# Low-rank layer of a fused two-layer kernel: chunk order 0, 1, 2, 3 in place of 0, 2, 1, 3

**Trace summary.** How to read it: one execution, slowest core, us unless ns; L and a number is a source line. 1 busy time by engine, 2 the same in 40 slices (tenths; PEclk the granted TensorE clock), 3 DMA queues, 4 the chain that set the end, 5 groups by cost and what they waited for, 6 DMA issues and landing times. The chain is left out here.

```text
span 1044.4 us, 18136 instructions
## 1 busy us (share of the span) xinstructions
PE 926.0 (89%) x6702; PEld 465.0 (45%) x6702; DVE 703.4 (67%) x1537; ACT 585.1 (56%) x1118; POOL 229.1 (22%) x515
## 2 busy tenths in 40 slices
PE   5237999999999999889999788995899999999898
PEld 3212333333327776556777444553333333333554
DVE  7978999998415655666474384446989999841542
ACT  2334777878746665223767423343368788884332
POOL 4551333222110012410010140113022222221100
PEclk9655999999979999999999899997599999998999
DMA  4151112100011000000000100005211110000000
GB/s 106 53 159 32 33 33 94 32 3 3 2 35 77 1 1 1 2 1 1 1 2 1 47 11 20 1 1 173 69 34 32 33 33 2 3 2 1 1 21 20
DMA packets 23871, 30.68 MB, mean 29 GB/s; under 512 B 5840, under 2 KB 16464, under 8 KB 23504
## 3 DMA queue, kind: packets, MB, share of 16 engines
q1 hardware_dynamic: 23784, 29.54, 9.6%
HBM read 21.79 MB, written 7.34 MB: 28 GB/s over the span
## 5 line engine op out<-in xcount | busy, mean ns | idle before, releaser
L1389 DVE TENSOR_REDUCE negmax<-side_ps 128x2 f32<-128x1024 f32 (+3 forms) x256 | 286.0, 1169 | 26.9 <-PE side_ps L1277 26.1
L1462 ACT ACTIVATE probs<-score_ps 128x512 f32<-128x512 f32 (+2 forms) x360 | 177.3, 566 | 49.5 <-PE score_ps L1312 47.9
L1462 ACT ACTIVATE probs_lent<-score_ps 128x512 f32<-128x512 f32 (+2 forms) x280 | 140.4, 573 | 61.5 <-PE score_ps L1312 60.7
L1312 PE MATMUL score_ps<-q_stack,k_stack 54*128 54x512 bf16 (+3 forms) x768 | 168.1, 350 | 5.7 <-ACT probs_lent L1462 2.0
L1277 PE MATMUL side_ps<-k_stack,q_stack 54*128 54x512 bf16 (+3 forms) x768 | 136.3, 364 | 7.3 <-DVE negmax L1389 6.5
L1973 DVE SCALAR_TENSOR_TENSOR x<-banks,share,x 128x128 f32<-128x128 f32 x256 | 71.9, 345 | 75.0 <-PE banks L1924 74.1
L1924 PEld LDWEIGHTS banks<-w_moe,square 128*128 128x128 f32 x768 | 100.4, 191 | 46.5 <-issue 41.3
L1924 PE MATMUL banks<-w_moe,square 128*128 128x128 f32 x768 | 101.6, 275 | 0.8 <-DVE x L1973 0.4
L1909 PE MATMUL banks<-xT_first,w_moe 128*128 128x512 f32 x192 | 99.7, 605 | 0.0
L1312 PEld LDWEIGHTS score_ps<-q_stack,k_stack 54*128 54x128 bf16 x768 | 54.2, 96 | 94.3 <-ACT probs L1462 38.7
L1335 PE MATMUL sums_ps<-probs,v_tok 128*9 128x512 f32 (+3 forms) x848 | 91.7, 513 | 1.0 <-ACT sums L1452 0.8
(11 more groups left out here) (279 smaller groups left out, 1371.4 us busy)
## 6 DMA issues: line engine op xcount, KB each, us to landing
parts_rot<-probs_lent SPq DMA_DIRECT2D x4, 768.0 KB, 3.7
q_stack<-rows SPq DMA_DIRECT2D x192, 2.0 KB
parts_ali<-probs_lent SPq DMA_DIRECT2D x4, 768.0 KB, 3.9
w_pair<-w_pair SPq DMA_DIRECT2D x1, 2561.0 KB, 8.7
w_moe<-w_moe SPq DMA_DIRECT2D x1, 1540.0 KB, 6.7
q_stack<-parts_rot SPq DMA_DIRECT2D x16, 96.0 KB
k_stack<-parts_rot SPq DMA_DIRECT2D x16, 96.0 KB
q_stack<-parts_ali SPq DMA_DIRECT2D x16, 96.0 KB
```

The costliest lines, as they stand in the source:

```text
L1312: last = pe.matmul(score_slot(m)[:, at:at + b - a], k_stack[own(s), first + kt * P:first + (kt + 1) * P], q_stack[own(s), first + a:first ...
L1389: last = dve.tensor_reduce(negmax[:, :, pair, first:first + step * (len(segments) - 1) + 1:step], bank[:, :, 0:len(segments) * n_keys * P] ...
L1462: act.activation(probs_of(g, i)[:, j, 0:w], score_slot(m)[:, 0:w], ACT.Exp).then_inc(exp_done.sem, 1)
```

**Old kernel.**

| what | value |
|---|---|
| median of 3 runs | 1052.87 us (1047.44 to 1053.01) |
| profiled execution, its own time | 1046.96 us |
| its span | 1044.4 us |
| mean granted TensorE clock | 0.922 |
| store of a chunk's parts (768 KB in four), median from issue to landing | 3.9 us |
| PE busy over the span | 926.0 us (89%) |
| DVE, ACT, POOL busy | 703.4 us (67%), 585.1 us (56%), 229.1 us (22%) |
| stretch 600 to 620 us (recurrence, first norms) | PE busy 15.49 of 20, DVE 17.53 |
| stretch 620 to 640 us (routing, first low-rank products) | PE busy 16.48 of 20, DVE 11.34 |
| stretch 640 to 700 us (low-rank layer) | PE busy 59.41 of 60, DVE 27.10 |
| stretch 700 to 710 us (first projections) | PE busy 6.43 of 10, DVE 6.22 |
| stretch 710 to 722 us (last projections) | PE busy 8.31 of 12, DVE 4.96 |

**Reference program.**

```python
# recurrence over the sequence axis of (n, b, d): here n is the batch of 2, so two steps
feat = x @ W_in; V, Q, Fg = split(feat, 3)          # gelu, gelu, sigmoid
lam = lb + (1 - lb) * Fg;  K = 1 - lam
S = lam_t * S + k_t * v_t;  o_t = q_t . S           # per 2x2 head
x = x + o @ W_out
# top-2 low-rank layer ("LoRA"), 8 experts of rank 16, hidden width 512
p = softmax(ln(x) @ gate_w.T + gate_b)              # top 2 picks per token
h = relu(ln(x) @ wi.T + bi + B_e (A_e ln(x)))       # for each of the two picks e
x = x + gate * ((h_1 + h_2) @ wo.T + bo)
# then q, k, v = ln(x) @ w_attn.T for attention with ALiBi, 16 heads of 8, per batch
```

**Change tried.**

`SLOTS` becomes the plain order, so places and chunks are the same. The vector engine's queue at the start is put in another order: stats of chunk 1 come behind the second half's multiplications and its first add, and chunk 0 is scaled between the stats of chunks 1 and 2. At the end PE turns the last chunk behind the projection of chunk 2 in place of ahead of it; ACT's copy and DVE's scaling of the last chunk move in the same way.

```diff
--- before.py
+++ after.py
@@ -1595,7 +1595,7 @@
 PAIRED = CHUNK // BATCH
 HALF_CW = CW // BATCH
 ROUTE_TILES = TILES // 2
-SLOTS = (0, 2, 1, 3)
+SLOTS = (0, 1, 2, 3)
 IN_ORDER = [list(range(CHUNK * c, CHUNK * (c + 1))) for c in range(CHUNKS)]
 TILE_OF = [[b * SEQ_TILES + PAIRED * c + r for b in range(BATCH) for r in range(PAIRED)] for c in range(CHUNKS)]
 
@@ -3114,7 +3114,7 @@
                 if c < 2:
                     pe.wait_ge(lora.second_relu.sem, lora.second_relu.at(ALL - 2 + 2 * c))
                     pe.wait_ge(lora.side_used.sem, lora.side_used.at(2 + 2 * CHUNKS))
-                if c == 2:
+                if c == LAST:
                     second.turn(pe, LAST)
                 second.wait_xT(pe, SLOTS.index(c))
                 operands.project(pe, c)
@@ -3159,15 +3159,17 @@
             for h in range(HALVES):
                 rec.products_dve(dve, h)
             rec.times_dve(dve, 0)
-            for b in range(BATCH):
-                rec.add_dve(dve, 0, b)
-                first.stats(dve, b)
+            rec.add_dve(dve, 0, 0)
+            first.stats(dve, 0)
+            rec.add_dve(dve, 0, 1)
             rec.times_dve(dve, 1)
-            for c in (0, 1):
-                first.scale(dve, c)
-            for b in range(BATCH):
-                rec.add_dve(dve, 1, b)
-                first.stats(dve, 2 + b)
+            rec.add_dve(dve, 1, 0)
+            first.stats(dve, 1)
+            first.scale(dve, 0)
+            first.stats(dve, 2)
+            first.scale(dve, 1)
+            rec.add_dve(dve, 1, 1)
+            first.stats(dve, 3)
             dve.wait_ge(*loaded)
             lora.route_scores(dve, 0)
             first.scale(dve, 2)
@@ -3199,9 +3201,9 @@
             second.stats(dve, LAST)
             for c in (0, 1):
                 operands.rest_of(dve, c)
+            operands.rest_of(dve, 2)
             second.scale(dve, LAST)
-            for c in (2, LAST):
-                operands.rest_of(dve, c)
+            operands.rest_of(dve, LAST)
 
         @block.gpsimd
         def _(pool):
```

**After the run.** The edit cost 0.71% of the run time.

| | before | after |
|---|---|---|
| median | 1050.81 us (20 runs, 1038.28 to 1054.34) | 1057.25 us (20 runs, 1049.09 to 1059.71) |
| ratio, with 95% interval | 1 | 1.0071 [1.0047, 1.0095] |
| profiled execution: time, span, granted clock | 1046.96, 1044.4, 0.922 | 1057.36, 1055.6, 0.914 |

The account below looks back on a forecast made before the run. PE was taken to bound the layer, with waits deciding only its start and end; +2.6 us at the start and +2.2 us at the end gave near +5 us, so 1057.5 us, range 1051.5 to 1062.5 us.

Parts of the forecast that it names:

- What acts: Whole layer: PE busy 59.41 of 60 us keeps its products, so the change acts only at the layer's start and end.
- The start: Layer start: first logits need chunk 1 and begin at 623.3 us against 620.67 us, +2.6 us.
- the scaling of chunk 1: Layer start: chunk 1's add at about 616 us, its scaling from 620.7 to 621.8 us, logits 1.5 us behind.
- The end: Stage end: last scaling near 714 us, not 708.75 us, behind chunk 0's store and chunk 2's rests; about +2.2 us.
- The step that failed: Stage end: scaling to last copy, 10.5 us, loses chunk 2's projection (3 us); copy near 721.5 us against 719.25 us.
- what follows the logits: Behind the logits: base products, low-rank products and picks, a serial chain through one bank, move along by +2.6 us.
- The other side: Both ends: chunk 1 almost as early, chunk 2's projection in the gap saves 3 us; about 1050 us; faster by over 0.5%: 0.09.
- the sum of 5 us: Whole kernel: +2.6 us at the start and +2.2 us at the end, near +5 us, so 1057.5 us.

**Why the prediction was right in its time and sign, and where two of its steps missed.**

The prediction was 1057.5 us, slower by about 5 us, and the kernel measured 1057.25 us, with a ratio to before of 1.0071 [1.0047, 1.0095].

The main cause is that both ends of the low-rank stage, where TensorE isn't the limit, have a longer chain of waits: 2.56 us at the start and 3.38 us at the end, 5.9 us together in the traces. With TensorE's gaps filled in both kernels by products that nobody reads, 4.4 us of the 6.9 us between their means stay.

1. What acts: the prediction said that the layer itself keeps its products and that only the ends matter. That held. Between the first product with the picks and the first projection, the kernel with all gaps of PE (TensorE) filled took 69.70 us in the new order and 69.72 us in the old. Without the filling the two traces differ there, which point 5 takes up.

2. The start. It was priced at 2.6 us: chunk 1's tokens come from the second half of the recurrence, and the first logits now need them. Measured: the logits come 18.08 us behind the first sums product, against 15.52 us, a difference of 2.56 us. It is 18.08 us in each of the three kernels with the new start and unfilled gaps (17.6 us in the two with filled ones), and 15.5 us in each of three with the old start. Two small misses nearly cancelled: with the 0.4 us by which the trace after is ahead put back, the scaling of chunk 1 ended 0.5 us sooner than forecast, and the logits followed 1.9 us behind it, not 1.5 us. The new start with the old end took 1055.13 us against 1051.05 us, ratio 1.0045 [1.0022, 1.0069]: most of the loss.

3. The end. The prediction had the mechanism right: DVE (VectorE) begins the last scaling only behind chunk 2's rests (its share in splitting q and k), whose slot waits for the store of chunk 0. It put the scaling 5.25 us later. Counted from the first projection it came 12.71 us behind, against 7.70 us, so 5.01 us later. With only the last scaling and its copy put ahead again, the time from the first projection to the attention fell from 23.32 to 20.29 us (19.94 us before), and the kernel from 1057.25 to 1053.19 us (by the means from 1056.20 to 1053.02 us).
   What missed is the size: +2.2 us was forecast, +3.38 us measured. The step that failed is that without chunk 2's projection the last copy would follow 7.5 us behind the last scaling (10.5 less 3 us). It took 9.20 us (723.35 to 732.55 us). Timeline of before:

   ```profile
   711.37 1.12 PE L1724 MATMUL turn_ps<-const,normed 128*128 128x128 f32 x4 [4.93 <-DVE normed L1713]
   ...
   712.27 3.01 PE L2971 MATMUL banks<-xT,ali 128*128 128x512 f32 x4
   ...
   716.01 1.88 PE L2971 MATMUL banks<-xT,ali 128*128 128x512 f32 x4
   ```

   From scaling to last copy it had been 10.50 us; chunk 2's projection, now out of the way, had taken 3.74 us of that (712.27 to 716.01 us), not 3; but three terms came on top. PE must now wait for the turned chunk's copy to SBUF, which had run beside chunk 2's projection: 1.79 us from the turn to the projection against 0.90 us. PE had idled for 7.6 us, and the last q and k products ran at a granted clock of 0.55 (728.0 to 731.5 us), 3.52 us against 1.88 us; before, it was chunk 2's that came first behind the gap, with 3.01 us. So the last copy came 4.54 us behind their start, against 3.24 us. The scaling itself took 0.25 us longer. 10.50 - 3.74 + 0.89 + 1.30 + 0.25 = 9.20 us. The last copy is thus 5.01 - 1.30 = 3.71 us later, and the attention 3.38 us: it no longer waits for its load, and begins 1.41 us behind the start of that copy, against 1.74 us.

4. The clock, which the sum left out at the start: what follows the logits was to move along unchanged. In the profiled execution of the kernel after, the logits lasted 3.55 against 2.01 us and the first product with the picks came 5.76 us later, 3.2 us beyond the chain. The granted clock was 0.67 in 620 to 640 us against 0.91. It went down behind gaps of PE of 1.8 and 1.7 us ahead of two turns, where PE had had one of 0.8 us. The Trainium skill (TensorE: Matmul & The Clock Gate, What's actually happening) says that the default state is throttled and activity releases it. The trace agrees: with those gaps filled by products that nobody reads, the clock held until the logits, which lasted 1.92 us, and the kernel took 1052.93 us against 1057.25 us.
   But this is not the main cause of the difference. The old start meets the lower clock as well: with the old start and the end alone changed, the first product with the picks came 2.33 us later than before and the logits lasted 2.91 us, against 2.01 us. With all gaps filled the kernel before fell by 5.6 us (1051.32 to 1045.71 us), the kernel after by 7.0 us (1057.25 to 1050.24 us); by the means the falls are 3.0 and 5.6 us. The two filled kernels stay 4.4 us apart by their means (95% interval 3.1 to 5.6 us), near the 5.4 us of their chains (logits 2.10 us, end 3.29 us; their traces differ by 1.70 us more, in products that ran at a lower clock behind the logits), where the unfilled ones are 6.9 us apart (4.4 to 9.5 us). So some 2.5 us of the difference may be the gaps and the clock behind them; the intervals are too wide to be sure of that share.

5. The layer's 4.2 us. The two traces also differ by 66.37 against 70.60 us within the layer, with a granted clock of 0.77 in 640 to 660 us while PE was busy without a pause (0.50 and busy 5.00 of 5 us at 650 to 655 us), against 1.00 before. The kernel before with filled gaps had it too (69.72 us), and the new start with the old end did not (66.38 us), so the new order neither is needed for it nor forces it. Its cause is open, and so is whether the new order meets it more often; that it came with every execution of the one and none of the other fits the timed difference of 6.4 us badly, as 5.9 and 4.2 us would make 10.1 us. The clock of the whole kernel varies without any edit: of 35 executions of the kernel before, the 10 under 1047 us had a mean granted clock of 0.920 to 0.930, the 23 over 1049 us one of 0.914 to 0.920. The stretch is a large part of why the traces stand 10.4 us apart where the medians stand 6.4 us apart.

6. The other side. The strongest way to a faster kernel was that chunk 2's projection in PE's gap would shorten the end by its 3 us, to about 1050 us. It wins nothing even with the queues put right: the attention then waits 2.87 us for its load of the first two chunks' parts, and the stretch stays at 20.29 us. The time of the new end alone, 1050.61 us against 1051.05 us, ratio 1.0009 [0.9977, 1.0042], can't settle the price of the end by itself; the trace of that kernel (23.97 us) and the run with the last scaling put ahead again carry it.

That the forecast fell so close to the measured median owes something to luck: it started from the 1052.87 us of three runs, where 20 runs gave 1050.81 us, and the sum of 5 us was 1.4 us (by the medians) to 1.9 us (by the means) too small.

**What to carry to other kernels.**

The order of chunks through a layer should follow the order in which their inputs are finished: the first routing waits for the later of its two chunks, and the layer behind it is a serial chain. Here a wait of 2.56 us more made the kernel with the new start alone 4.1 us slower by the medians, 4.7 us by the means. When work is moved into an engine's gap, look at the queues of the other engines: the item that ends the stage must not stand behind one that waits for a store, and a copy that was hidden behind the moved product comes to light. And judge by distances between marks in both traces, not by spans: here 4.2 us of the 10.4 us lay in a stretch that the timed runs don't bear out.

**What the runs showed of the hardware.**

- PE at half clock while busy: 650 to 655 us of the kernel after had PE busy for 5.00 of 5 us at a granted clock of 0.50. Both kernels with filled gaps had 0.83 over 20 us of unbroken work. A busy PE is thus no proof of a full clock.
- Extra products whose results nobody reads can pay: six of 384 columns in PE's gaps brought the kernel after from 1057.25 to 1052.93 us, ten, on another chip, brought it to 1050.24 us, and six brought the kernel before from 1051.32 to 1045.71 us (ratio 0.9961 [0.9936, 0.9986]). They narrowed the spread but did not lower its fastest time: with them 12 executions lay between 1045.05 and 1050.01 us, without them 23 lay between 1037.84 and 1054.01 us.
- The last scaling (four tiles, DVE) took 2.82 us in the kernel after, while POOL's low parts ran beside it from 723.56 us; the scaling of chunk 1, four tiles of the same size, took 1.11 us at 619.78 us, beside POOL's small steps. The Trainium skill (SBUF — State Buffer, SBUF: two separate sides) says that GpSimd and some VectorE forms lock a shared port pair for a whole instruction. The durations (2.82 and 1.11 us) agree with that; no run here took POOL's work away to show it.
